# Attention scores: row scores in two slots of two PSUM banks with one maximum over 768 columns, column scores in two banks

## What was changed

Row scores now use two slots of two banks each (4 and 5, 6 and 7). Both halves of a row go into one slot, one semaphore step follows the second, and one reduction over 2 x 384 columns writes the row's maximum; the small VectorE instruction that joined two half maxima is gone. The maxima, the sums and the spread reciprocals each take a whole slot, the spread as six transposes and one ScalarE copy of 768 columns. Column scores rotate through banks 2 and 3, the projections through banks 0 to 3.

```diff
@@ score_slots
-        for half in range(2 if r < STEPS else 0):
-            slot["row", r, half] = len(slot)
+        if r < STEPS:
+            slot["row", r] = len(slot)
...
-        if G >= 0 and c % 24 in (SPREAD_STEP, SPREAD_STEP + 1):
-            slot["spread", G, c % 24 - SPREAD_STEP] = len(slot)
+        if G >= 0 and c % 24 == SPREAD_STEP:
+            slot["spread", G] = len(slot)
@@ VectorE
-            def row_max(r, half):
-                k = slot["row", r, half]
-                dve.wait_ge(s_ps, 2 * r + half + 1)
-                v.tensor_reduce(mxh[:, r % 24, half:half + 1], ps[:, 5 + k % 3, 0:HALF], AX.X,
-                                ALU.max).then_inc(row_free[k % 3], 1)
+            def row_max(r):
+                k = slot["row", r]
+                dve.wait_ge(s_ps, r + 1)
+                if r % 24 == 0 and r >= 24:
+                    dve.wait_ge(m_parts, r // 24)
+                v.tensor_reduce(mxv[:, r % 24:r % 24 + 1], ps[:, 4 + 2 * (k % 2):6 + 2 * (k % 2), 0:HALF], AX.XY,
+                                ALU.max).then_inc(row_free[k % 2], 1)
             def max_parts(G):
-                for half in range(2):
-                    k = slot["row", 24 * G + 23, half]
-                    dve.wait_ge(row_free[k % 3], k // 3 + 1)
-                link(v.tensor_tensor(mxv[:], mxh[:, :, 0], mxh[:, :, 1], ALU.max))
+                k = slot["row", 24 * G + 23]
+                dve.wait_ge(row_free[k % 2], k // 2 + 1)
@@ ScalarE
-                sc_.copy(rec[:, half * HALF:(half + 1) * HALF], ps[:, 5 + k % 3, 0:HALF]).then_inc(row_free[k % 3], 1)
+                sc_.copy(rec.rearrange("p (a b) -> p a b", a=2), ps[:, 4 + 2 * (k % 2):6 + 2 * (k % 2), 0:HALF]).then_inc(
+                    row_free[k % 2], 1)
...
-                    sc_.activation(pbuf[:, u % NPB, half * HALF:(half + 1) * HALF], ps[:, 2 + (2 * u + half) % 3, 0:HALF],
+                    sc_.activation(pbuf[:, u % NPB, half * HALF:(half + 1) * HALF], ps[:, 2 + (2 * u + half) % 2, 0:HALF],
                                    ACT.Exp).then_inc(p_sb, 1)
@@ TensorE
-                if item >= 5:
-                    pe.wait_ge(qkv_sb, item - 4)
+                if item >= 4:
+                    pe.wait_ge(qkv_sb, item - 3)
...
             def bank_for(k):
-                if k >= 3:
-                    pe.wait_ge(row_free[k % 3], k // 3)
-                return 5 + k % 3
+                if k >= 2:
+                    pe.wait_ge(row_free[k % 2], k // 2)
+                return 4 + 2 * (k % 2)
             def row_scores(r, half):
...
-                bank = bank_for(slot["row", r, half])
-                scores(stackQ, stackK, G, n // 4, n % 4, half, SK, ps[:, bank, 0:HALF]).then_inc(s_ps, 1)
+                k = slot["row", r]
+                bank = bank_for(k) if half == 0 else 5 + 2 * (k % 2)
+                last = scores(stackQ, stackK, G, n // 4, n % 4, half, SK, ps[:, bank, 0:HALF])
+                if half == 1:
+                    last.then_inc(s_ps, 1)
             def column_scores(u, half):
...
-                if k >= 3:
-                    pe.wait_ge(p_sb, k - 2)
-                scores(stackK, stackQ, G, n // 4, n % 4, half, SK + 3, ps[:, 2 + k % 3, 0:HALF]).then_inc(st_ps, 1)
+                if k >= 2:
+                    pe.wait_ge(p_sb, k - 1)
+                scores(stackK, stackQ, G, n // 4, n % 4, half, SK + 3, ps[:, 2 + k % 2, 0:HALF]).then_inc(st_ps, 1)
```

More of the change, by code:

```diff
@@ L100, in score_slots @@
             slot["sum", G] = len(slot)
-        if G >= 0 and c % 24 in (SPREAD_STEP, SPREAD_STEP + 1):
-            slot["spread", G, c % 24 - SPREAD_STEP] = len(slot)
-    for name in (("sum", B * AG - 1), ("spread", B * AG - 1, 0), ("spread", B * AG - 1, 1)):
+        if G >= 0 and c % 24 == SPREAD_STEP:
+            slot["spread", G] = len(slot)
+    for name in (("sum", B * AG - 1), ("spread", B * AG - 1)):
         slot[name] = len(slot)
@@ L276, in build @@
         rwide = sb("rwide", [P, S])
-        mxh = sb("mxh", [P, 24, 2])
         mxv = sb("mxv", [P, 24])
@@ L341, in build @@
             sem, "qkv_ps qkv_sb s_ps m_T m_parts st_ps p_sb o_sb r_ps r_wide rT_ps o_n pr_ps h_att".split())
-        row_free = [sem(f"row_free_{i}") for i in range(3)]
+        row_free = [sem(f"row_free_{i}") for i in range(2)]
         ld_max = sem("ld_max")
@@ L479, in load_maxima @@
                 k = slot["max", G]
-                sp.wait_ge(row_free[k % 3], k // 3 + 1)
+                sp.wait_ge(row_free[k % 2], k // 2 + 1)
                 for s in range(4):
@@ L607, in _ @@
                         k = slot["sum", G]
-                        pool.wait_ge(row_free[k % 3], k // 3 + 1)
+                        pool.wait_ge(row_free[k % 2], k // 2 + 1)
                         if G >= 1:
-                            pool.wait_ge(rT_ps, 2 * G)
+                            pool.wait_ge(rT_ps, G)
                         g.tensor_copy(rwide[:].rearrange("p (a b) -> p a b", b=32),
@@ L613, in _ @@
                         w = oT[:, G % AG, (G // AG) * S:(G // AG + 1) * S]
-                        for half in range(2):
-                            k = slot["spread", G, half]
-                            pool.wait_ge(row_free[k % 3], k // 3 + 1)
+                        k = slot["spread", G]
+                        pool.wait_ge(row_free[k % 2], k // 2 + 1)
                         g.tensor_tensor(w, w, rec, ALU.mult).then_inc(o_n, 1)
@@ L1016, in projected @@
                         dve.wait_ge(part3, n - 2)
-                    v.scalar_tensor_tensor(out=rest[:, n % 3], in0=ps[:, item % 5, 0:HALF],
+                    v.scalar_tensor_tensor(out=rest[:, n % 3], in0=ps[:, item % 4, 0:HALF],
                                            scalar=(1.0 if n % 2 else qscale[:, n // 4 % AG:n // 4 % AG + 1]),
@@ L1021, in projected @@
                     dve.wait_ge(qkv_ps, item + 1)
-                    v.tensor_copy(va[:, b * TB + n - 12], ps[:, item % 5, 0:384]).then_inc(qkv_sb, 1)
+                    v.tensor_copy(va[:, b * TB + n - 12], ps[:, item % 4, 0:384]).then_inc(qkv_sb, 1)
             def invert(G):
@@ L1028, in invert @@
                     dve.wait_ge(r_wide, G - 1)
-                v.reciprocal(rinv[:, G % 2], ps[:, 5 + k % 3, 0:24]).then_inc(row_free[k % 3], 1)
-            def row_max(r, half):
-                k = slot["row", r, half]
-                dve.wait_ge(s_ps, 2 * r + half + 1)
-                v.tensor_reduce(mxh[:, r % 24, half:half + 1], ps[:, 5 + k % 3, 0:HALF], AX.X,
-                                ALU.max).then_inc(row_free[k % 3], 1)
+                v.reciprocal(rinv[:, G % 2], ps[:, 4 + 2 * (k % 2), 0:24]).then_inc(row_free[k % 2], 1)
+            def row_max(r):
[5 more added lines that the diff above has]
+                                ALU.max).then_inc(row_free[k % 2], 1)
             def max_parts(G):
-                for half in range(2):
-                    k = slot["row", 24 * G + 23, half]
-                    dve.wait_ge(row_free[k % 3], k // 3 + 1)
-                link(v.tensor_tensor(mxv[:], mxh[:, :, 0], mxh[:, :, 1], ALU.max))
+                k = slot["row", 24 * G + 23]
+                dve.wait_ge(row_free[k % 2], k // 2 + 1)
                 link(v.tensor_scalar(mxp[:, :, 0], mxv[:], -1.0, None, ALU.mult))
@@ L1053, in max_rows @@
                     dve.wait_ge(ld_max, 64 * G)
-                v.tensor_copy(maxrow[:], ps[:, 5 + k % 3].bitcast(BF16)[:, 0:S]).then_inc(row_free[k % 3], 1)
+                v.tensor_copy(maxrow[:], ps[:, 4 + 2 * (k % 2)].bitcast(BF16)[:, 0:S]).then_inc(row_free[k % 2], 1)
             for item in range(18):
@@ L1060, in _ @@
                 if r < STEPS:
-                    row_max(r, 0)
-                    row_max(r, 1)
+                    row_max(r)
                     if r < 18:
@@ L1250, in second_part, with spread @@
                 sc_.copy(parts[:, n % 4, 1], rest[:, n % 3]).then_inc(part2, 1)
-            def spread(G, half):
-                k = slot["spread", G, half]
-                act.wait_ge(rT_ps, 2 * G + half + 1)
+            def spread(G):
+                k = slot["spread", G]
+                act.wait_ge(rT_ps, G + 1)
                 if G >= 1:
                     act.wait_ge(o_n, G)
-                sc_.copy(rec[:, half * HALF:(half + 1) * HALF], ps[:, 5 + k % 3, 0:HALF]).then_inc(row_free[k % 3], 1)
+                sc_.copy(rec.rearrange("p (a b) -> p a b", a=2), ps[:, 4 + 2 * (k % 2):6 + 2 * (k % 2), 0:HALF]).then_inc(
+                    row_free[k % 2], 1)
             for n in range(4 * B * AG):
@@ L1263, in _ @@
                     act.wait_ge(split_out[n % 4], 16 * (n // 4))
-                sc_.activation(parts[:, n % 4, 0], ps[:, item % 5, 0:HALF], ACT.Copy,
+                sc_.activation(parts[:, n % 4, 0], ps[:, item % 4, 0:HALF], ACT.Copy,
                                scale=(1.0 if n % 2 else qscale[:, n // 4 % AG:n // 4 % AG + 1])).then_inc(part1, 1)
@@ L1282, in _ @@
```

(20 more changed lines are left out.)

## What the kernel has to compute

```python
def _L1_attn_ref(x, w_qkv, b_qkv, scale, w_proj, b_proj):
    b, n, c = x.shape                                   # 2, 768, 192
    h = scale.shape[0]                                  # 12
    d = c // h                                          # 16
    qkv = (x @ w_qkv + b_qkv).reshape(b, n, 3, h, d)
    q, k, v = qkv[:, :, 0], qkv[:, :, 1], qkv[:, :, 2]
    attn = jnp.einsum('bihd,bjhd->bhij', q, k) * scale[None, :, None, None]
    if n > 1:
        mask = jnp.zeros((n, n), dtype=bool).at[1:, 1:].set(jnp.eye(n - 1, dtype=bool))
        attn = jnp.where(mask[None, None], -jnp.inf, attn)
    attn = jax.nn.softmax(attn, axis=-1)
    out = jnp.einsum('bhij,bjhd->bihd', attn, v).reshape(b, n, c)
    return out @ w_proj + b_proj
```

## Baseline

| what | value |
|---|---|
| runs | 1072.5, 1074.54, 1066.79 us; median 1072.5 |
| profiled execution | 1074.91 us, span 1073.2 us |
| busy share of the span | TensorE 84%, VectorE 46%, ScalarE 28%, GpSimd 23% |
| attention, first projection to last output matmul | about 491 to 781 us |
| first projections, rows begin | 491 to 585 us (row scores from 520) |
| rows and columns together | 585 to about 745 us |
| columns alone | about 745 to 777 us |
| granted TensorE clock, share of full speed | 0.72 in 520 to 558, 0.75 in 558 to 585, 0.91 in 585 to 620, 1.00 from 620 to 840 |

### Profiler output for the unedited kernel

The page is one execution under the profiler, slowest core; times in us unless marked ns, Lnnn a source line. Parts: engine busy times, 40 slices in busy tenths (PEclk is TensorE's granted clock), DMA queues, the critical chain, the costliest instruction groups (busy, mean ns, idle before and its releaser), DMA issues.

```text
span 1073.2 us, 15156 instructions
## 1 busy us (share of the span) xinstructions
PE 904.4 (84%) x5538; PEld 640.9 (60%) x5539; DVE 494.6 (46%) x1205; ACT 304.6 (28%) x702; POOL 250.6 (23%) x246
## 2 busy tenths in 40 slices
PE   2675898896899999988778999998889909999993
PEld 1153665655677777755433555655552608999993
DVE  5978267311111111364448877874059971222221
ACT  0000344120222222314121666666622101211210
POOL 7771001025000000173230000000112112454432
PEclk9955598598999999998866999999999868999997
DMA  8500930002011111232860023300124012676751
GB/s 194 156 3 0 286 112 1 0 26 74 26 37 33 33 37 34 63 86 85 148 149 20 6 42 47 46 3 2 34 84 174 1 55 70 187 223 181 229 154 14
DMA packets 76421, 84.67 MB, mean 79 GB/s; under 512 B 12089, under 2 KB 67634, under 8 KB 76360
## 3 DMA queue, kind: packets, MB, share of 16 engines
q1 hardware_dynamic: 66760, 71.15, 24.3%
q0 software_dynamic: 9600, 12.69, 5.1%
HBM read 63.06 MB, written 20.64 MB: 78 GB/s over the span
## 4 chain that ended last, share of the span: by engine, by line
PE 61%; DVE 13%; POOL 10%; issue 5%; DMA 5%; ACT 3%; SPq 1%; ACTq 0%; DVEq 0%; POOLq 0%
PE ps L1590 8%; PE ps L1765 6%; PE ps L1505 6%; PE ps L1782 5%; PE ps L1639 5%; PE ps L1486 4%; PE ps L1487 4%; PE ps L1772 3%; POOL arena L559 3%; POOL arena L553 2%; DVE tidx L1089 2%; DVE tval L1088 2%; POOL sorted_x L584 2%; DVE arena L1091 2%; PE ps L1496 2%
## 5 line engine op out<-in xcount | busy, mean ns | idle before, releaser
L1590 PE MATMUL ps<-arena 99*128 99x384 bf16 (+1 forms) x576 | 139.4, 343 | 21.5 <-DVE mxh L1034 11.9
L1034 DVE TENSOR_REDUCE mxh<-ps 128x1 f32<-128x384 f32 x288 | 140.6, 550 | 36.6 <-PE ps L1590 22.0
L1279 ACT ACTIVATE arena<-ps 128x384 f32<-128x384 f32 x288 | 119.9, 498 | 84.9 <-PE ps L1593 53.8
L1590 PEld LDWEIGHTS ps<-arena 99*128 99x128 bf16 (+1 forms) x576 | 53.3, 101 | 85.2 <-DVE mxh L1034 23.8
L967 DVE COPY arena<-ps 128x768 f32<-128x768 f32 x31 | 29.7, 958 | 160.4 <-PE ps L1496 160.4
L593 POOL DMA_INDIRECT arena<-sorted_y,slots x24 | 23.1, 961 | 196.7 <-DMA sorted_y<-arena 189.8
L652 POOL DMA_INDIRECT out<-arena,slot_id x32 | 46.1, 1441 | 97.9 <-DVE arena L1126 90.5
L1765 PE MATMUL ps<-arena 128*128 128x192 f32 x384 | 67.6, 334 | 1.3 <-ACT arena L1304 1.3
L1117 DVE TENSOR_TENSOR arena<-arena,ps 128x384 f32<-128x384 f32 x48 | 26.6, 554 | 87.4 <-ACT arena L1310 84.4
L1505 PE MATMUL ps<-arena 128*128 x372 | 65.7, 326 | 1.1 <-DVE arena L967 1.1
L1765 PEld LDWEIGHTS ps<-arena 128*128 128x128 f32 x384 | 65.1, 196 | 1.7 <-ACT arena L1304 1.7
(11 more groups left out here) (307 smaller groups left out, 1554.5 us busy)
## 6 DMA issues: line engine op xcount, KB each, us to landing
arena<-in_expert_head SPq DMA_DIRECT2D x16, 768.0 KB, 4.5
arena<-in_expert_down SPq DMA_DIRECT2D x16, 576.0 KB, 7.1
split_rows<-arena SPq DMA_DIRECT2D x24, 288.0 KB, 2.6
arena<-split_rows SPq DMA_DIRECT2D x72, 96.0 KB, 4.2
arena<-in_expert_tail SPq DMA_DIRECT2D x16, 384.0 KB, 5.1
arena<-in_down SPq DMA_DIRECT2D x9, 576.0 KB
arena<-in_up SPq DMA_DIRECT2D x9, 384.0 KB
sorted_x<-zero SPq DMA_DIRECT2D x1, 2976.0 KB, 15.4
```

Of the source, the lines that this page charges most:

```text
L1034: v.tensor_reduce(mxh[:, r % 24, half:half + 1], ps[:, 5 + k % 3, 0:HALF], AX.X, ALU.max).then_inc(row_free[k % 3], 1)
L1279: sc_.activation(pbuf[:, u % NPB, half * HALF:(half + 1) * HALF], ps[:, 2 + (2 * u + half) % 3, 0:HALF], ACT.Exp).then_inc(p_sb, 1)
L1590: last = mm(o, x[0:rows, G % 3, s, i * P:(i + 1) * P], y[0:rows, G % 3, s, half * HALF:(half + 1) * HALF], start=True, stop=not diag)
```

## Forecast, written ahead of the run

TensorE's issue was taken as almost full before, the column bank's turn as the limit after. Terms of +14, +5 and +5 us, less 1 to 2 us, were summed to about +22 us: 1094 us, range 1076 to 1112.

## Measured

Change in run time: +3.5%.

The changed kernel takes 1108.51 us (median; 1105.18 to 1110.35) against 1071.29 us before (1066.79 to 1074.54): ratio 1.0347, 95% interval 1.0300 to 1.0394. It is slower by 37 us. The profiled executions differ by 30.3 us (spans 1103.5 and 1073.2).

The account below looks back on a forecast made before the run.

Parts of the forecast that it names:

- Main cause: Joint loop and tail: two column banks instead of three allow 1.0 us a step, where TensorE needs about 0.8 to 0.83.
- the bank turns in about 1.0 us, plain periods of 5.3 us: Column scores: 0.43 us to the exponential's start, 0.50 us exponential, 0.05 us semaphore; four-step periods rise from 4.77 to 4.84 us.
- the first step behind the values is free and the other three stretch: Joint loop: only the step after the value product starts with free banks; three of four stretch by 0.15 to 0.2 us.
- The term of 14 us, 28 plain periods at 0.5 us each: Joint loop: plain periods become about 5.3 us, adding 14 us over 28 of them.
- maxima, sums and reciprocals cost 1 us more per group: Head groups: each takes one of two slots and the row behind waits; about +1 us per group, +5 us in all.
- The tail without rows: Columns alone, after the rows end: seven periods go from 4.3 to about 5.0 us, +5 us.
- the rows-only lead-in gives back 1 to 2 us: Rows alone, ahead of the columns: paced by VectorE, whose cheaper reductions save 1 to 2 us.
- an estimate of 0.88 us a row: Row maxima on VectorE: one 768-column reduction saves a start, taking 0.88 us a row instead of 0.97.
- The other side: Joint loop: columns run without stalls and shorter reductions show, some 0.3 us in each of 28 periods; 1064 us, no separate chance.
- The forecast's turn of a row slot (1.9 us): Row scores: a slot is held from first matmul until the whole row is reduced; two slots allow 0.93 us a step.

## Review

### Why the prediction was right on the main cause and missed one stretch

**Main cause.** The forecast was 22 us more; 37 us were measured, so the time came out at the slow end of the range, with 15 us that the sum did not have. Column scores had three banks and now have two. A bank is busy from the start of its matmul, through the exponential, to the semaphore that lets TensorE write it again. With only the third column bank taken from the kernel before, steps start 0.98 us apart (matmul starts at 604.65, 605.63 and 606.61 us), where TensorE needs about 0.83 us to issue a step (4.77 us a period before, less 1.44 us for the values, over four steps), and the kernel took 1096.13 us against 1074.88, which is 21 us of the 37. TensorE's waits for exponentials tripled (14.5 to 47.6 us, and to 46.2 us with the column bank alone taken away) while its waits for row maxima stayed (4.8 to 4.1 us). When each row's reduction was cut in half in the changed kernel, plain periods (four steps and the product with the values, no other work between) did not move (5.25 to 5.44 us); when each exponential was cut in half, the stretch of 217.6 us lost 16.1 us.

**The step that the bank turns in about 1.0 us, plain periods of 5.3 us: right.** It was read from the start of one matmul to the start of its exponential (0.43 us), the exponential's 0.50 us and a small estimate for the way back. Measured: 0.98 to 1.03 us, periods of 5.26 to 5.45 us against 4.77 to 4.84 before.

**The step that the first step behind the values is free and the other three stretch: right.** Of a group of 24 steps (six periods) the time rose from 32.74 to 36.22 us, of which two column banks alone make 35.11. **The term of 14 us, 28 plain periods at 0.5 us each, was too large.** Only some periods of a group are plain; the others lasted 5.2 to 6.6 us already, and two of them hardly stretched: the one with the maxima (5.40 us before, 5.39 with two column banks) and the one behind the spread (6.59, 6.68). With the column bank alone taken away, the 26 periods from the first value product to the last with rows took 151.2 us against 140.8: 10.4 us.

**The step that maxima, sums and reciprocals cost 1 us more per group: right in size.** The slots of two banks add 36.22 less 35.11, 1.1 us a group, and over the 26 periods 6.0 us (157.2 against 151.2), of which 1.6 us lie in two periods next to a value product at the low clock. It sits in the period with the maxima (6.11 against 5.39 us) and the one behind the spread (7.07 against 6.68). When each row's reduction was cut in half, these two fell to 5.71 and 6.73 us. Over the whole kernel this share is small: with the low clock ahead of the columns removed, the changed kernel took 1.0225 of before, the two column banks alone 1.0202, and those intervals overlap.

**The tail without rows: right mechanism, size too small.** Predicted +5 us at 5.0 us a period; measured 5.08 us in its plain periods against 4.27 to 4.36, and 8.9 us in all (9.8 with the column bank alone taken away). Two of its value products ran at the low clock, 2.5 and 2.7 us in place of 1.44, which is 2.4 us of it. Such slow products came in every profile but that of the kernel before: one with four projection banks, three with the column bank alone taken away. The share of the change in them was not separated. That the whole stretch with columns came out close to the forecast (25.3 us; forecast 14, 5 and 5, together 24) is luck in part, as 10.4 in place of 14 us and 8.9 in place of 5 us nearly cancel.

**The step that the rows-only lead-in gives back 1 to 2 us: wrong.** It was counted by VectorE's time alone, from an estimate of 0.88 us a row; a row's maximum took 0.957 us, and even without the low clock the stretch gave back nothing that is clear of its variation (93.0 us against 93.4). In the changed kernel's profile the stretch from the first projection to the first column score grew from 93.4 to 101.2 us. TensorE kept 1.2 GHz through six value projections (3.41 us each with a row between, in place of 1.73, six times 1.68 us or 10.1 us more). They began 66.9 us after the first projection and not 69.1, which leaves 7.9 us; that begin lay between 67.2 and 70.7 us in kernels with the old slots, so it is no clear gain. The sum of 22 us lacked this term; the 37 us measured are about 21 from the column banks, 8 to 13 from the low clock (8 by the profiles, 10 by the medians, 13 by the ratios to the kernel before), and 2 to 5 from the slots. One wait more in the first twelve rows, which stopped TensorE half a row earlier, brought 1.73 us and 93.0 us back and the time from 1108.51 to 1098.05 us. So the wider reductions and the new slots do not by themselves keep the clock low; the wait changed only when TensorE stalls, which the new slots had moved. That this timing decides is argued from that one wait, and what follows limits it. Four projection banks alone changed nothing (1073.31 us).

What exactly decides whether the clock stays low is open. With the kernel before and its projections issued half a row earlier, the low clock held from 517 to 560 us and was gone for all but the first of the value projections. That kernel took 1.0039 of before. The Trainium skill, page "TensorE: Matmul & The Clock Gate", section "Part 1: The HAM clock gate", says that TensorE rises to 2.4 GHz once it has been kept busy. Here it was busy for all of 21 us at 1.2 GHz; the measurement decides, and that rule would not have forecast the stretch.

**The other side** (the bank turns in less than 1.0 us and the shorter reductions gain, 1064 us): no run showed it. A maximum over 768 columns takes 957 ns, the two before started 484 ns apart, so VectorE saved next to nothing, and it was not the limit. The forecast's turn of a row slot (1.9 us) was loosely added, as its three terms of 0.4, 0.4 and 0.958 us make 1.76; nothing in its sum hung on it.

### What to carry to other kernels

Count a PSUM bank's turn from matmul start to the reader's start, plus the reader's duration, plus the way back, multiply by the tiles of a step and divide by the number of banks: where that exceeds the time in which TensorE issues the step, a bank less costs the difference in each step that had no longer wait of its own, even where both engines have idle time. Merging two reads that already ran back to back saved next to nothing here (957 ns against 968), and it holds twice the space until the whole is read. When a change lets an engine run further ahead before it stalls, look at TensorE's granted clock behind the stall in both profiles before explaining the rest of the time.

### What the runs showed of the hardware

- TensorE can issue without a break and stay at 1.2 GHz: 21 of 21 us busy at a granted clock of 0.50 in the changed kernel (554 to 575 us), 42.88 of 43 us in the kernel before with its projections moved. Of the four profiled kernels with the new slots three showed the first (the changed one, and those with half the reduction and half the exponential); the one with the rows held back did not. Three of the four profiled kernels with the old slots had 2.4 GHz throughout the same work (granted clock 0.99 to 1.00). What triggers it was not settled.
- Such a stretch costs little where TensorE would otherwise wait (43 us at half the clock, and the stretch ahead of the columns took 93.6 us against 93.4), and half its length where TensorE is the limit (10.1 of the 20.5 us of six value projections).
- A single 768-column maximum took 957 ns where two of 384 back to back took 968 ns (twice 484).
